# A four-layer graph network on one core: the clears of the maxima in layer 0, split in two and tied to the chain of states

### What is the reference?

```python
basis, widx = _spline_basis(pseudo)                       # 4 of 25 taps per edge
xw = jnp.einsum('nf,kfo->nko', x, weight)
msg = jnp.einsum('es,esf->ef', basis, xw.reshape(-1, F_OUT)[col[:, None] * KTOT + widx])
x_root = x @ root_weight
alpha = x_root[row] @ att_weight[:F_OUT] + msg @ att_weight[F_OUT:]
alpha = jnp.where(alpha > 0, alpha, NEG_SLOPE * alpha)
amax = jax.ops.segment_max(alpha, row, num_segments=N_NODES)
ex = jnp.exp(alpha - amax[row])
denom = jax.ops.segment_sum(ex, row, num_segments=N_NODES)
out = jax.ops.segment_sum(msg * (ex / (denom[row] + 1e-16))[:, None], row, num_segments=N_NODES)
return out + x_root + bias
...
# layer 1
x_cand = jax.ops.segment_max(v, col, num_segments=num_nodes)
return jnp.maximum(x_cand, x[:, -v.shape[-1]:])
```

### Which lines change?

Each clear of 1056 KB is issued as two halves of 528 KB. While `g - CHAIN_LAG` is a group, SyncE waits ahead of the first half until the scatter of the second column (of the third and fourth: ahead of the second half) of the group six before has landed. The 49 clears stay in their order, behind the key loads.

```diff
+CHAIN_LAG = 6
...
+            def clear_half(g, n):
+                rows = P * CR // 2
+                sp.dma_start(M.maxes[2 * rows * g + rows * n:2 * rows * g + rows * (n + 1), :].rearrange("(p r) w -> p (r w)", p=P),
+                             M.zeros[:, 0:CR // 2 * M.maxes.shape[1]]).then_inc(cleared, 16)
+
             def keys_and_clears(g, u, i):
                 if live(g):
                     sp.wait_ge(keys_free, g + 1)
                     sp.nop(nofuse=True)
                     spread_keys(sp, M, "src", keys, u, g, keys_in)
                 if live(g - CLEAR_LAG):
-                    clear_rows(sp, M, (M.maxes,), g - CLEAR_LAG, cleared)
+                    for n in range(2):
+                        if live(g - CHAIN_LAG):
+                            sp.wait_ge(state_out[2 * n + 1], 16 * (g - CHAIN_LAG + 1))
+                            sp.nop(nofuse=True)
+                        clear_half(g - CLEAR_LAG, n)
 
             each_group(keys_and_clears, extra=CLEAR_LAG)
-            sp.wait_ge(cleared, 16 * NG)
+            sp.wait_ge(cleared, 16 * NG * 2)
```

### What did one profiled run look like?

One profiled execution on the slowest core, in us unless ns is written; L12 is line 12 of the kernel. 1 busy time (PEld: TensorE's weight loads), 2 busy tenths in 40 slices (PEclk: granted clock), 3 DMA queues, 4 the chain that ended last, 5 costly groups with the idle time before them and its releaser, 6 DMA issues. The chain is left out here.

```text
span 4725.0 us, 36347 instructions
## 1 busy us (share of the span) xinstructions
PE 2309.7 (49%) x8270; PEld 1585.4 (34%) x8270; DVE 3228.4 (68%) x9249; ACT 1214.0 (26%) x2584; POOL 3516.2 (74%) x3174
## 2 busy tenths in 40 slices
PE   4077666651222222225666666566666355555540
PEld 2033333320111111113444444344444344444430
DVE  7088887864565656657777777588877576766666
ACT  2033333321222222222222222222222222222222
POOL 7777777756777777777777777678777677778765
PEclk9577778775555555556667766666666566666665
DMA  7623232343333333323333333466665455555448
GB/s 276 238 57 92 81 92 81 88 141 87 104 95 105 106 105 97 102 75 71 67 65 62 67 66 61 88 144 142 140 141 133 104 111 110 117 116 118 105 99 339
DMA packets 396085, 530.51 MB, mean 112 GB/s; under 512 B 248682, under 2 KB 281499, under 8 KB 381147
## 3 DMA queue, kind: packets, MB, share of 16 engines
q0 software_dynamic: 166208, 97.04, 16.3%
q1 hardware_dynamic: 102458, 228.53, 14.5%
q10 hardware_dynamic: 127200, 202.61, 12.7%
HBM read 337.20 MB, written 190.72 MB: 112 GB/s over the span
## 5 line engine op out<-in xcount | busy, mean ns | idle before, releaser
L1279 POOL DMA_INDIRECT sums<-e_part,sum_at x392 | 622.0, 1587 | 155.5 <-issue 111.5
L1415 PE MATMUL e_psB<-e_WB,e_hT 128*128 128x512 f32 x392 | 322.7, 919 | 234.0 <-DVE e_prod L1479 234.0
L1257 PE MATMUL e_psV<-e_V,e_same 128*128 128x33 f32 x1176 | 294.5, 339 | 278.1 <-ACT e_part L2009 237.3
L292 PE MATMUL e_psT<-ident,H 128*128 128x128 f32 x98 | 33.8, 448 | 697.4 <-ACT H L285 697.4
L1257 PEld LDWEIGHTS e_psV<-e_V,e_same 128*128 128x128 f32 x1176 | 252.8, 263 | 339.8 <-issue 205.4
L1279 POOL DMA_INDIRECT square_sums<-e_part,square_at x196 | 311.0, 1586 | 69.2 <-issue 58.2
L1259 PE MATMUL e_psV<-e_V,e_cross 128*128 128x33 f32 x1764 | 361.8, 337 | 0.0
L292 PE MATMUL e_psT<-ident,e_h 128*128 128x128 f32 x294 | 93.7, 384 | 537.8 <-ACT e_h L285 194.6
L1259 PEld LDWEIGHTS e_psV<-e_V,e_cross 128*128 128x128 f32 x1764 | 327.6, 260 | 0.0
L609 PE MATMUL e_psX<-e_WB,e_hT 128*128 128x425 f32 x392 | 251.4, 733 | 145.7 <-DVE e_prod L749 122.4
L498 POOL DMA_INDIRECT e_old<-softmax,softmax_at x196 | 198.1, 1011 | 114.9 <-issue 81.0
(11 more groups left out here) (321 smaller groups left out, 7913.4 us busy)
## 6 DMA issues: line engine op xcount, KB each, us to landing
H<-softmax ACTq DMA_DIRECT2D x33, 1632.0 KB, 7.3
softmax<-H ACTq DMA_DIRECT2D x1, 53312.0 KB, 145.9
e_nA<-maxes ACTq DMA_DIRECT2D x33, 1584.0 KB, 8.3
maxes<-zeros SPq DMA_DIRECT2D x49, 1056.0 KB, 5.9
sums<-zeros SPq DMA_DIRECT2D x49, 528.0 KB, 5.2
e_keys<-keyT_src SPq DMA_DIRECT2D x98, 256.0 KB, 3.5
e_keys<-keyT_dst SPq DMA_DIRECT2D x98, 256.0 KB, 3.4
d_S<-square_sums SPq DMA_DIRECT2D x17, 792.0 KB, 8.8
```

What stands on the lines that cost most here:

```text
L292: last = self.nc.tensor.transpose(psT[:, n, :], rows.rearrange("p a f -> p (a f)"), self.M.ident[:, :])
L1257: last = nc.tensor.matmul(psV[:, j, :], same[:, j, :], V[:, j, 0:width], start=True, stop=j == G - 1)
L1279: nc.gpsimd.indirect_dma_start(out=sums, out_offset=rows_at(at, G * g + j), in_=part[g % 2][:, j, :], in_offset=None, compute_op=ALU.add). ...
L1415: nc.tensor.matmul(psB[j % 2][:, :, :].rearrange("p f b -> p (f b)"), hT[:, 0, :], WB2[:, j, :, :].rearrange("p f b -> p (f b)"), start=Tr ...
```

### How long did it take before?

| what | value |
|---|---|
| median of three runs | 4726.65 us |
| the profiled execution's own time | 4726.7 us |
| its span | 4725.0 us |
| busy over the span: GpSimd, VectorE, TensorE | 74%, 68%, 49% |
| starts of key loads in layer 0 | 319.24, four later 387.02, 32 later 979.68, the last 1002.63 us |
| clears of `maxes` | 49, of 1056 KB each, median 5.7 us to landing, longest 18.4 |
| GpSimd's indirect transfers, 320 to 1000 us | 148 state gathers, 148 state scatters, 200 gathers of X |
| mean of one issue: state gather, scatter, gather of X | 1.01, 1.00, 0.99 to 1.00 us |

### What was expected?

The prediction took GpSimd's issues and its waits for scatters to bound layer 0. Its terms, -18 - 8 + 13 + 2 = -11 us, led from 4726.65 us to a forecast of 4715 us, between 4698 and 4735.

### What happened to the run time?

Faster: a run takes 0.67% less time than it did.

The changed kernel takes 4694.21 us (median of four runs, 4692.58 to 4697.5) against 4725.52 us for the kernel before: a ratio of 0.9933, with a 95% interval of 0.9921 to 0.9944. The profiled execution took 4697.5 us, its span is 4695.8 us.

The account below looks back on a forecast made before the run.

Parts of the forecast that it names:

- The mechanism: Layer 0, steady groups: a clear sent beside a scatter delays its landing, so the gather behind it starts late.
- the claim that GpSimd sets the pace: Layer 0, 387 to 980 us: 13.4 GpSimd issues a group at 1.3 us each fill 17.2 of 18.5 us.
- two thirds of the 27 us to go: 18 us: Layer 0, gathers of states: of some 27 us of waits above the usual 0.3 us each, pacing removes 18 us.
- The key loads still go out where they did, and keep the rest: Layer 0, steady groups: key loads stay in place and keep what remains of the 27 us after 18 us go.
- the excess: Layer 0: waits of 70.9 us in 146 gathers, some 27 us more than the usual 0.3 us each.
- The forecast's own first sum: Layer 0, steady group of 18.5 us: 13.4 issues at 1.3 us are 17.2 us, the rest mostly waits for scatters.
- 8 us won by not sending eleven clears at once: Layer 0's end: eleven clears sent at once at 1003.00 us fill the DMA engines; pacing them wins 8 us.
- 13 us lost to the nine halves: Layer 0's end: nine halves (4.75 MB) start only after the last scatter lands; with latency 13 us, all on the path.
- 2 us for the last steps of the chain: Layer 0's end: halves running beside the ten last steps of the chain may cost 2 us.
- the forecast net of 6: Layer 0's end, up to the last scatter: 8 us won by paced clears, less 2 us for the last chain steps.
- The range: Whole kernel: between 4698 and 4735 us, around a forecast time of 4715 us.

### Why the direction was right and the size wrong

**The main cause.** In layer 0 GpSimd issues every gather and scatter, and from 387 us on its issue stream sets the pace. Before the change, 63 of the 129 scatters of states in the 32 groups from 387 to 980 us ran beside a clear of 1056 KB; they landed 3.9 us after their issue in the median and up to 6.0, the other 66 after 2.2 us and none after more than 2.8. GpSimd, which must see a scatter land before it gathers the next states, has two or three gathers of X to issue in between, and reaches the gather of states 3.9 or 5.1 us after the last scatter's issue began; a later landing makes it stand still. That happened in 21 of the 64 half groups. After the change each clear starts when a scatter has landed, only two short waits are left (0.7 us together), and 32 groups take 555.7 us instead of 592.7, one issue every 1.295 us without a break. These 37.0 us are the gain: the rest of layer 0 gives 3 us of them back, layer 1 starts 33.9 us earlier, and the whole kernel takes 31 us less. Three runs isolate the place in time. The two halves without the waits gave nothing (1.0019 of the time before). The undivided clear, tied to the landing of a scatter, gave nearly everything (0.9937, the change itself 0.9933). The same undivided clear, tied to the landing of the gather behind it, a moment 7.0 us later in the median at which GpSimd issues the next scatters, made the kernel slower than it was (1.0061).

That transfers issued by SyncE and by GpSimd share their path is in the Trainium skill (DMA: Bandwidth & Descriptors, "Issuing engines are not separate DMA queues": they run on the same 16 DMA engines and interleave). The trace agrees: before the change 20 scatters were issued together with or within 0.8 us behind a clear, and each landed within 0.2 us of that clear's landing, 5.1 to 6.0 us after its own issue. The Trainium skill (the same page, "Queues, rings and completion order") also says that a completion signal lands only after every earlier write of its DMA engine, across queues. What was late here was the data itself: the 16 data packets of a scatter beside which nothing else of SyncE ran start 1.6 to 1.7 us after its issue (medians), and the last packet of those 20 scatters started 4.5 to 5.3 us after it. A held-up signal is not needed to explain the landing.

**The mechanism** that the forecast named, a clear beside a scatter delays the gather behind it, held, and so did the claim that GpSimd sets the pace: with the waits gone its issues fill the stretch (429 at 1.295 us are 555.6 us).

**The step that failed: "two thirds of the 27 us to go: 18 us. The key loads still go out where they did, and keep the rest."** That is, the forecast took 27 us of waits before the gathers of states, let the change remove two thirds of them, and left the rest to the loads of keys that SyncE still issues beside the scatters. The 32 groups won 37.0 us, and the term was mis-sized in three places:
- The key loads, of 256 KB, keep nothing. They still go out between two scatters (562.28 us, between 561.37 and 562.66), and they do delay the scatters that they run beside (63 of them, landing after 2.9 us in the median), but at most to 3.9 us, and GpSimd is busy about that long with the gathers of X. A gather of states waits 0.311 us, which is the 0.30 us between any two issues. All of the excess went, not two thirds.
- The excess was undercounted. The forecast read one row of waits, and a second row (two gathers, 5.1 us) was left out. In the 32 groups the waits before 128 gathers fell from 64.0 + 5.1 = 69.1 us to 39.8: 29.3 us.
- Of the time of the issues themselves the forecast had no term. An issue became shorter, 431.17/432 = 0.998 against 424.45/429 = 0.989 us, together 3.7 us; why, the runs do not show. And three issues fewer fall between the two key loads, 3.9 us with their gaps. These three sums make 36.9 of the 37.0 us.

The forecast's own first sum pointed there: 13.4 issues a group at 1.3 us are 17.4 us, not the 17.2 that it says, and what is left of a group of 18.5 us is 1.1 us, or 35 us in 32 groups. After the change a group takes 17.4 us.

**The end of the layer** was forecast as 8 us won by not sending eleven clears at once, 13 us lost to the nine halves that wait for the last scatter, and 2 us for the last steps of the chain. Between the last key load and the last scatter the change won 6.5 us, close to the forecast net of 6, but by luck: when the clears were sent at once again, with the steady groups still paced, only 3.5 us of that were lost, so the term of 8 was of the right kind and too large. The other 3.0 us came with the paced steady groups; how, no run shows. The last steps of the chain lost nothing: from one step's first scatter to the next pass 6.8 us (1050.77 to 1057.57), as before the change (1056.77 to 1063.61).

Behind the last scatter the change lost 6.3 us, not 13. The halves did take their forecast time: the last landed at 1077.52 us, 13.1 us behind the last scatter's landing. But the forecast let the layer end with that landing. Before the change layer 1's first gather starts 7.9 us after it; after the change it starts 1.1 us after the last half is there. So 6.9 us that follow the scatter in any case now run beside the halves; what fills them the profile does not show.

**The range** reached 17 us below the forecast time and had no room for that: with -37 in place of -18 and the other terms as forecast, the sum is -30 us, beyond the lower edge of -29.

### What carries over to other kernels?

Bulk transfers that nobody waits for are not free: put them where the small transfers that an engine does wait for are not in flight, and tie them to a completion that opens such a gap. The landing of the last small transfer was such a moment here (0.9937 of the time before); 7 us later, at the next small transfer's issue, was worse than no tie at all (1.0061). A small transfer may be late for as long as the engine has other work to issue: here 3.9 us cost nothing. To size such a change, take all waits above the usual gap between issues on the pacing engine, over every row of the view, or take the whole time less its issues at their usual distance; then look at the end of the loop, where tied transfers run out late.

### What did the runs show that was not expected?

- A key load of 256 KB between two scatters delays them (2.9 us to landing in the median, against 2.2) and costs the chain nothing: a gather of states waits 0.311 us. With a clear of 1056 KB or two of 528 KB at the same place as well, it waits 0.51 to 0.57 us.
- Splitting a transfer without moving it was slightly harmful, if anything: 1.0019 (1.0010 to 1.0029).
- Between the two layers 10.09 us pass from the last scatter's issue to the next layer's first gather, with or without the paced steady groups, as long as the clears have landed before. Nine halves (4752 KB) that land 13.1 us behind that scatter lengthen this by 6.3 us only: the next layer starts 7.9 us after the last scatter's landing or 1.1 us after the last clear's, whichever is later, and so it did with whole clears at the end too (1.1 us).
